# A ternary feed-forward moved into the pairs of the cross-attention before it

## The diff under test

The stage F is dropped as a stage. Its work is cut into eight chunks of 256 tokens and each chunk into steps; a pair of stage A has two steps (half steps), chunk f does what belongs to place `at` in step 4 f + at, and steps 33 to 46 run after the last pair. The loops over the pairs are unrolled in the program of every engine. The quantised tokens are scaled before the first projection and split in two fp32r parts, so the projection has twice the matmuls and its result needs no scaling; the convolution reads that result from PSUM, its middle tap on ScalarE, its side taps on VectorE. SiLU is one instruction for a chunk. Banks of PSUM are handed out anew, and one of the three VectorE copies of the transposed probabilities and the last piece move to ScalarE. Not shown here: buffers, and the old code of F, which goes.

```diff
-CHUNK = 512
+CHUNK = 256
+HID_BUFS = 3
+GROUPS = HT // 2
+FFN_STEPS = 4 * CHUNKS + 15
+def chunk_at(step, at):
+    f, late = divmod(step - at, 4)
+    return [f] if late == 0 and 0 <= f < CHUNKS else []
...
# TensorE
+            def hidden_group(q):
+                f, m = divmod(q, GROUPS)
+                if q:
+                    pe.wait_ge(s.taps_done, 2 * q)
...
+                for n in range(2):
+                    cols = slice((2 * m + n) * P, (2 * m + n) * P + P)
+                    for a in range(KT):
+                        pe.matmul(bank(1, CHUNK, at=n * CHUNK), w1q[:, a, cols], xsT_hi[:, a, :], start=a == 0, stop=False)
+                        mm = pe.matmul(bank(1, CHUNK, at=n * CHUNK), w1q[:, a, cols], xsT_lo[:, a, :], start=False, stop=a == KT - 1)
+                mm.then_inc(s.h_ps, 1)
+            def ffn(step):
+                for m in range(GROUPS):
+                    for f in chunk_at(step, 9 + m):
+                        hidden_group(GROUPS * f + m)
...
+                for f in chunk_at(step, 8):
...
+                    for a in range(KT):
+                        for k in range(TPC):
+                            mm = pe.transpose(bank(3, P, at=a * CHUNK + k * P), xf[k][:, a * P:a * P + P], ident[:, :])
...
+                for f in chunk_at(step, 15):
...
+                    for k in range(TPC):
+                        mm = pe.transpose(bank(3, P, at=k * P), hmax[:, k * P:k * P + P], ident[:, :])
...
+                for f in chunk_at(step, 17):
+                    pe.wait_ge(s.diag_ready, TPC * (f + 1))
+                    for k in range(TPC):
+                        mm = pe.matmul(bank(3, P, at=k * P), ones[:, :], diag[:, k, :], start=True, stop=True)
...
+                for f in chunk_at(step, 18):
+                    pe.wait_ge(s.hq_ready, 2 * (f + 1))
+                    for k in range(TPC):
+                        for j in range(HT):
+                            mm = pe.matmul(bank(3, D, at=k * D), hq[:, j, k * P:k * P + P], w2q[:, j, :], start=j == 0, stop=j == HT - 1)
+                    mm.then_inc(s.o_ps, 1)
...
                 if not first:
                     transpose_xs()
                     project_s()
+                ffn(2 * i)
                 pe.wait_ge(s.probsA_ready, T["probsA"].up())
...
                 if not first:
                     weigh_s()
+                ffn(2 * i + 1)
                 pe.wait_ge(s.attT_ready, T["attT"].up())
...
# ScalarE
+            def centre_taps(q):
+                f, m = divmod(q, GROUPS)
+                act.wait_ge(s.h_ps, q + 1)
+                for n in range(2):
+                    j = 2 * m + n
+                    act.activation(hidden_f[:, f % HID_BUFS, j, :], bank(1, CHUNK, at=n * CHUNK), ACT.Identity,
+                                   bias=convb[:, j:j + 1], scale=convw[:, j, 1:2]).then_inc(s.h_mid, 1)
+            def ffn(step):
...
+                for f in chunk_at(step, 13):
+                    act.wait_ge(s.taps_done, HT * (f + 1))
+                    mine = hidden_f[:, f % HID_BUFS, :, :].rearrange("p j t -> p (j t)")
+                    act.activation(mine, mine, ACT.Silu).then_inc(s.silu_done, 1)
+                    if step < 2 * TILES:
+                        act.activation(reload[:, :], eps[:, :], ACT.Exp)
...
# GpSimd
+            def scale_half(f):
+                g.wait_ge(s.rows_ready, f + 1)
+                for j in range(GROUPS, HT, 2):
+                    mine = hidden_f[:, f % HID_BUFS, j:j + 2, :]
+                    g.tensor_tensor(mine, mine, rowscale[:, None, :].broadcast_to([P, 2, CHUNK]), ALU.mult).then_inc(s.half_scaled, 1)
...
# VectorE
+            def side_taps(q):
+                f, m = divmod(q, GROUPS)
+                v.wait_ge(s.h_mid, 2 * (q + 1))
+                for n in range(2):
+                    j = 2 * m + n
+                    acc, h = by_batch(hidden_f[:, f % HID_BUFS, j, :]), by_batch(bank(1, CHUNK, at=n * CHUNK))
+                    v.scalar_tensor_tensor(acc[:, :, 1:S], h[:, :, 0:S - 1], convw[:, j, 0:1], acc[:, :, 1:S], ALU.mult, ALU.add)\
+                     .then_inc(s.vec_step, 1)
...
+            def ffn(step):
+                for f in chunk_at(step, 8):
+                    rest_of_xf(f)
+                for m in range(GROUPS):
+                    for f in chunk_at(step, 9 + m):
+                        side_taps(GROUPS * f + m)
+                for f in chunk_at(step, 17):
+                    scale_hidden(f)
+                for f in chunk_at(step, 18):
+                    add_ffn(f)
+                for f in chunk_at(step, 15):
+                    hidden_steps(f)
+                for k in range(TPC):
+                    for f in chunk_at(step, 3 + 2 * k):
+                        moments_f(TPC * f + k)
+                    for f in chunk_at(step, 13 + k):
+                        hidden_max(f, k)
+                for f in chunk_at(step, 17):
+                    round_other(f)
+                for k in range(TPC):
+                    for f in chunk_at(step, 4 + 2 * k):
+                        quantise_x(TPC * f + k)
+            def vec_pair_a(i):
+                first, xi = i == 0, x[:, i, :]
+                if not first:
+                    norm_s(x[:, i - 1, :])
+                    ffn(2 * i - 1)
                 v.wait_ge(s.scores_ps, T["scores"].up())
                 v.tensor_reduce(small[:, 0:1], PS[:, 2048:2048 + NK], AX, ALU.max).then_inc(s.vec_step, 1)
...
+                if not first:
                     mask_s()
+                ffn(2 * i)
                 v.wait_ge(s.probsA_ready, T["probsA"].up())
...
+            for step in range(2 * TILES + 1, FFN_STEPS):
+                ffn(step)
+            v.wait_ge(s.x_done, XDONE_F)
```

More of the change, by code:

```diff
@@ L223, in build @@
         work = sb("work", [P, 2, KT * NKP])
-        hq_buf = sb("hq_buf", [P, 2048])
+        hidden_f = sb("hidden_f", [P, HID_BUFS, HT, CHUNK])
+        hq = sb("hq", [P, HT, CHUNK], BF16)
+        xsT_hi = sb("xsT_hi", [P, KT, CHUNK], F32R)
+        xsT_lo = sb("xsT_lo", [P, KT, CHUNK], F32R)
+        xf = [sb(f"xf{n}", [P, D]) for n in range(TPC)]
+        diag = sb("diag", [P, TPC, P])
+        rowscale = sb("rowscale", [P, CHUNK])
+        hmax = sb("hmax", [P, CHUNK])
+        reload = sb("reload", [P, 1])
         attn_ch = sb("attn_ch", [P, KT, P])
-        identb = sb("identb", [P, P], BF16)
         big = sb("big", [P, 4096])
@@ L263, in build, with by_batch @@
         pT_s = work[:, 0, 768:896]
[L265 to L274, removed]
+        x_amax, x_clip, x_inv, x_scale, x_step = (small[:, 8 + TPC * n:8 + TPC * n + TPC] for n in range(5))
+        h_amax, h_clip, h_inv, h_scale, h_step = (small[:, 20 + TPC * n:20 + TPC * n + TPC] for n in range(5))
+        def by_batch(m):
+            return m.rearrange("p (b t) -> p b t", b=BPC)
         qT = sideB[:, 0:256].rearrange("p (k t) -> p k t", k=KT)
@@ L497, in rsqrt @@
                 g.tensor_tensor(rstd[:, 1:2], rstd[:, 0:1], neghalf[:, :], ALU.pow).then_inc(s.ln_rstd, 1)
[L499 to L504, removed]
             def enter(phase, i, first=0):
@@ L512, in leave, with ffn @@
                     t.leave(phase, n, first)
+            def scale_half(f):
[3 more added lines that the diff above has]
+                    g.tensor_tensor(mine, mine, rowscale[:, None, :].broadcast_to([P, 2, CHUNK]), ALU.mult).then_inc(s.half_scaled, 1)
+            def ffn(at):
+                for f in chunk_at(at, 17):
+                    scale_half(f)
+                for _ in chunk_at(at, 3) + chunk_at(at, 5):
+                    rsqrt(mv_f, rstd_f)
             rsqrt()
             rsqrt()
-            with g.Fori(1, TILES - 1) as i:
-                enter("A", i, 1)
+            for i in range(1, TILES + 1):
                 rsqrt(mv_s, rstd_s)
[L519 to L543, removed]
+                ffn(2 * i - 1)
+                if i < TILES - 1:
+                    rsqrt()
+            for at in range(2 * TILES + 1, FFN_STEPS):
+                ffn(at)
             qb = Tally(B=1)
@@ L731, in copy_pT_s, with act_pair_a @@
                 act.wait_ge(s.spT_ps, T["spT"].up())
-                act.copy(pT_s, bank(1, P)).then_inc(s.spT_ready, 1)
-            def act_pair_a(first, last):
+                act.copy(pT_s, bank(2, P, at=384)).then_inc(s.spT_ready, 1)
+            def centre_taps(q):
[8 more added lines that the diff above has]
+                    for f in chunk_at(step, 9 + m):
+                        centre_taps(GROUPS * f + m)
+                for f in chunk_at(step, 8):
+                    act.wait_ge(s.xf_ps, f + 1)
+                    act.copy(xsT_hi[:, :, :].rearrange("p k t -> p (k t)"), bank(3)).then_inc(s.xf_hi_ready, 1)
+                for f in chunk_at(step, 17):
+                    act.wait_ge(s.rows_ps, f + 1)
+                    act.copy(rowscale[:, :], bank(3, CHUNK)).then_inc(s.rows_ready, 1)
+                for f in chunk_at(step, 13):
```

(204 more changed lines are left out.)

138 lines of the change are left out of this document (22 added, 116 removed).

## What the kernel has to compute

```python
x = x + _L0_xattn_ref(_layernorm(x), ctx_1024, Wq, Wk, Wv)
x = x + _L0_attn_ref(_layernorm(x), Wq, Wk, Wv)              # causal, 64 tokens of a batch
x = x + _L0_ffn_ref(_layernorm(x), w1, conv_w, conv_b, w2)   # the part that is moved
x = x + _L1_xattn_ref(...); x = x + _L1_attn_ref(...); x = x + _L1_ffn_ref(...)

def _L0_ffn_ref(x, w1, conv_w, conv_b, w2):
    h = bit_linear(x, w1)                       # 256 -> 1024
    h = depthwise_conv1d(h.transpose(0, 2, 1), conv_w, conv_b)   # 3 taps along the tokens of a batch
    h = jax.nn.silu(h.transpose(0, 2, 1))
    return bit_linear(h, w2)                    # 1024 -> 256
def act_quant(x):                               # per token, in bit_linear
    scale = 127.0 / jnp.clip(jnp.max(jnp.abs(x), axis=-1, keepdims=True), 1e-05)
    return jnp.clip(jnp.round(x * scale), -128, 127) / scale
```

## Baseline

| what | value |
|---|---|
| median of the timed runs | 2910.5 us |
| the profiled execution: its time, its span | 2910.0 us, 2908.3 us |
| busy, share of the span | TensorE 87%, VectorE 59%, ScalarE 46%, GpSimd 31% |
| one pair in stage A, from 90 to 370 us | 20.8 us on average |
| the feed-forward's chunks: first GpSimd instruction of each | 382.1, 443.4, 504.8, 566.2 us |
| last pair's self-attention norm, first norm of stage B written | 367 us, 627 us |

### One profiled run, no edit

How to read it: one execution, slowest core, us unless ns; L and a number is a source line. 1 busy time by engine, 2 the same in 40 slices (tenths; PEclk the granted TensorE clock), 3 DMA queues, 4 the chain that set the end, 5 groups by cost and what they waited for, 6 DMA issues and landing times.

```text
span 2908.3 us, 76158 instructions
## 1 busy us (share of the span) xinstructions
PE 2535.7 (87%) x32240; PEld 2148.8 (74%) x32244; DVE 1727.1 (59%) x2970; ACT 1337.5 (46%) x2130; POOL 907.7 (31%) x910
## 2 busy tenths in 40 slices
PE   6999933318999999999999999999999986999997
PEld 3555511117888888888888888888888864999997
DVE  3434367752465675665665665665666664677775
ACT  1211211114555555555555555555555532555554
POOL 1000023344434434434434434434434401111111
PEclk9999956558999999999999999999999986999999
DMA  8878780001101101101101101101101010666664
GB/s 334 324 309 324 288 262 0 0 18 36 46 25 36 39 28 36 39 28 36 39 28 36 39 28 36 39 28 36 39 28 37 28 49 8 209 205 211 212 204 144
DMA packets 60985, 283.13 MB, mean 97 GB/s; under 512 B 4881, under 2 KB 35986, under 8 KB 46098
## 3 DMA queue, kind: packets, MB, share of 16 engines
q1 hardware_dynamic: 52562, 268.73, 25.6%
q0 software_dynamic: 8160, 10.29, 2.2%
HBM read 247.45 MB, written 33.65 MB: 97 GB/s over the span
## 4 chain that ended last, share of the span: by engine, by line
issue 37%; PE 27%; POOL 21%; DVE 7%; DMA 5%; ACT 3%; POOLq 1%; SPq 0%; ACTq 0%; DVEq 0%
POOL k_lo L561 7%; POOL ctx_lo L569 6%; PE PS L1060 3%; PE PS L1040 3%; PE PS L1428 2%; PE PS L1429 2%; PE PS L1430 2%; POOL qbd_lo L574 2%; DMA unit_raw<-in_experts 2%; PE PS L1352 1%; DMA sum_d<-scaled,xg 1%; PE PS L1188 1%; POOL sideB L588 1%; PE PS L1176 1%; DVE mpart L1696 1%
## 5 line engine op out<-in xcount | busy, mean ns | idle before, releaser
L1696 DVE TENSOR_REDUCE mpart<-PS 128x1 f32<-128x802 f32 (+1 forms) x512 | 484.8, 985 | 254.8 <-PE PS L1176 253.3
L869 ACT ACTIVATE probs<-PS 128x1024 f32<-128x1024 f32 (+1 forms) x416 | 413.4, 1025 | 218.6 <-PE PS L1352 218.6
L569 POOL TENSOR_TENSOR ctx_lo<-ctx_raw,ctx_hi 128x801 fp32r<-128x801 f32 x128 | 223.4, 1756 | 360.8 <-ACT ctx_hi L804 352.3
L561 POOL TENSOR_TENSOR k_lo<-probs,k_hi 128x400 fp32r<-128x400 f32 (+1 forms) x256 | 248.9, 972 | 262.8 <-ACT k_hi L792 262.8
L1352 PE MATMUL PS<-qbd_hi,k_hi 64*128 64x256 f32 (+1 forms) x1664 | 314.0, 374 | 0.0
L1176 PE MATMUL PS<-k_hi,qbd_hi 128*128 128x512 f32 (+2 forms) x1024 | 266.2, 361 | 28.6 <-POOL ctx_lo L569 14.1
L791 ACT COPY probs<-PS 128x400 f32<-128x400 f32 (+1 forms) x256 | 126.3, 493 | 243.0 <-PE PS L1156 213.5
L1163 PE MATMUL PS<-wkv_hi,ctx_hi 128*128 128x256 f32 (+1 forms) x832 | 236.5, 284 | 0.0
L1188 PE MATMUL PS<-probs,vals 128*32 128x64 f32 x13312 | 234.7, 221 | 2.0 <-issue 1.8
L1352 PE MATMUL PS<-qbd_hi,k_lo 64*128 64x256 f32 (+1 forms) x1664 | 235.3, 279 | 0.5 <-issue 0.4
L1352 PE MATMUL PS<-qbd_lo,k_hi 64*128 64x256 f32 (+1 forms) x1664 | 234.7, 279 | 0.0
(11 more groups left out here) (321 smaller groups left out, 6229.6 us busy)
## 6 DMA issues: line engine op xcount, KB each, us to landing
unit_raw<-in_experts SPq DMA_DIRECT2D x46, 1536.0 KB, 6.9
ctxN<-in_ctxN SPq DMA_DIRECT2D x16, 3328.0 KB, 10.7
ctxT<-in_ctxT SPq DMA_DIRECT2D x16, 3204.0 KB, 10.5
ctx_raw<-in_ctxT SPq DMA_DIRECT2D x64, 801.0 KB, 4.5
slots_d<-pad_rows SPq DMA_DIRECT2D x2, 9360.0 KB, 44.8
xg<-slots_d SPq DMA_DIRECT2D x23, 260.0 KB, 2.7
x<-in_x SPq DMA_DIRECT2D x1, 2048.0 KB, 9.8
sum_d<-x SPq DMA_DIRECT2D x1, 2048.0 KB, 13.7
```

The costliest lines, as they stand in the source:

```text
L561: g.tensor_tensor(k_lo[:, n, a, c:c + width], k_raw[p % 2][:, 0:width], k_hi[:, n, a, c:c + width].bitcast(F32), ALU.subtract).then_inc(s. ...
L569: g.tensor_tensor(ctx_lo[:, a, cols], ctx_raw[:, cols], ctx_hi[:, a, cols].bitcast(F32), ALU.subtract).then_inc(s.ctx_lo_ready, 1)
L869: act.activation(probs[rows, t % PROBS, :], PS[rows, 1024 * (t % 2):1024 * (t % 2) + 1024], ACT.Exp).then_inc(s.pr_ready, 1)
L1696: v.tensor_reduce(mpart[:, pair, half:half + 1], PS[:, at:at + width], AX, ALU.max).then_inc(s.mx_red, 1)
```

## Forecast, written ahead of the run

It took TensorE, busy in 92% of a pair, to bound stage A, and VectorE to lead the removed feed-forward. 245 us less 95 us pair growth less 92 us tail saves about 58 us: 2852 us, range 2795 to 2902 us.

## Timing with the edit

New time over old: 0.9546, so faster.

The changed kernel takes 2779.3 us (median, 2777.07 to 2780.52) against 2910.4 us: a ratio of 0.9546, with a 95% interval of 0.9529 to 0.9563. It is 131.1 us faster; 2852 us was forecast.

A forecast was written before the change was run, and what follows sets the result against it.

The forecast's parts named there:

- some 14 us for two pairs: Stage A, TensorE: a chunk adds 9.1 us projection matmuls, 2 us small transposes and matmuls, 3 us output matmuls.
- 95 us over the pairs: Stage A: growth of the pairs from chunk work, taken as 16 us for two pairs in six stretches.
- six stretches: Stage A: the six two-pair stretches said to carry chunk work, at 16 us each, 95 us in all.
- VectorE ahead of the score maximum: Pairs of stage A: some VectorE chunk work precedes the score maximum, so TensorE waits; 16 us taken for two pairs.
- VectorE's share of a chunk: VectorE in the pairs: about 27 us a chunk for side taps, maxima, scaling, rounding, quantised tiles and small steps.
- 25 us free in two pairs: Stage A: VectorE's idle time in two pairs, set against about 27 us of chunk work.
- The tail: Steps 33 to 46, alone after the last pair: 32 us a chunk plus some 28 us, 92 us in all.
- The removed stage: Feed-forward stage, a lone chain led by VectorE: four 512-token chunks at 61.4 us, about 245 us given back.
- two chunks at 32 us in the forecast: Tail: eight groups of alternating projection, middle tap and side taps at about 6.5 us; with heavier half steps 32 us a chunk.
- what follows: End of the tail: SiLU, maxima, scales, rounding and the last output add some 28 us.

## Review

### Why the prediction was wrong

The forecast was right in its way (faster, by laying the feed-forward beside the pairs) and wrong in size: 58 us of gain against 131.1 us measured, and 2779.3 us lies under its range of 2795 to 2902 us.

**The main cause of the gain is the place of the work, and that was shown.** With the new form of the chunks kept and all of them run behind the last pair, the kernel took 2903.2 us, 6 us less than before. The other 124 us come from weaving alone. A chunk of 256 tokens costs 27.2 us behind the pairs, with VectorE busy in 22.0 us of it, and lengthens two pairs by 7.8 us when it stands in them. Against the run with all chunks behind the pairs, the stretch from the last pair's exponential to stage B is 160 us shorter, 5.9 chunks of 27.2 us, and the pairs end 35 us later.

**The step that failed: a chunk adds "some 14 us for two pairs" on TensorE, 95 us over the pairs.** Measured were 6.5 us of TensorE work for two pairs (38.57 to 45.07 us), 7.8 us for two pairs with the waits, where 16 us had been taken, and 33.6 us over all pairs. The step priced a matmul with 256 columns at the mean duration of one, 284 ns. Matmuls that follow each other overlap: in the pairs each lasts 0.28 us and the next begins after 0.12 us, so a group of eight takes 1.14 us and not 2.3 us, and the four groups of a chunk 4.6 us, not 9.1 us. The 16 output matmuls took 1.9 us, not 3 us. With the projection's matmuls doubled, 32 more were 3.49 us. A smaller part of the miss is the count: six stretches at 7.8 us would be 47 us, but the first two pairs that grew did so by only 0.6 us each (exponentials at 121.87, 143.53 and 165.16 us). The trace before had the warning in it, a group and one execution of it in TensorE's timeline:

```profile
L1049 PE MATMUL PS<-ident,big 128*128 128x128 f32 x48 | 6.1, 277 | 3.4 <-ACT big L738 3.4
```

```profile
292.05 1.64 PE L1049 MATMUL PS<-ident,big 128*128 128x128 f32 x13 [0.85 <-ACT big L738]
```

Thirteen transposes of 277 ns each, 3.6 us in sum, stood in 1.64 us.

The Trainium skill has both numbers, on its page "TensorE: Matmul & The Clock Gate": for a bf16 matmul at full clock the section "Single matmul latency" gives (398 + N)/2.4 ns, an estimate of 272 ns for N = 256, and "Back-to-back issue gap" N/2.4 + 2.5 ns for the isolated gap from one to the next, an estimate of 109 ns. The trace agrees for fp32r: 0.28 us and 0.12 us.

**VectorE ahead of the score maximum: right in kind, small in size.** The step reckoned that TensorE would wait for VectorE, and took 16 us for two pairs in all, 14 of them matmuls. In every second pair TensorE does wait longer for the exponential, 1.72 us where it was 0.85 us, and 0.79 us for the rounded hidden values; in the other it waits less (0.32 us), since an added group of matmuls fills the gap. TensorE's idle time grew by 1.3 us for two pairs in all, where 2 us had been added. VectorE's share of a chunk was put at 27 us and is 21.7 us (37.0 us in two pairs with a chunk, 15.3 us in two without); scaling and rounding took 2.6 us in the pairs (1.21, 0.69 and 0.66 us), where 5 us were reckoned. The old code's mean of 790 ns for 512 columns mixed roundings that ran beside GpSimd's scaling (2.77 us for two) with others (0.76 us for two).

**TensorE is not the only bound of a pair.** The step had VectorE with 25 us free in two pairs, for work of 27 us. In sum there was room, but not everywhere. One more VectorE instruction of 2.28 us beside each weighing made two pairs 4.97 us longer, though VectorE was idle for 12.9 of 49.9 us. TensorE's wait for the normalised attention output grew with it from 0.38 to 2.54 us in one of two pairs and from nothing to 1.00 us in the other. With the matmuls of the projection doubled two pairs grew by 2.4 of the 3.5 us. Both engines stand close to the chain that sets the pair.

**The tail was 16 us dearer in the forecast than in the run.** The removed stage was put at 245 us and the new tail at 92 us, 153 us less. From the last exponential to the first instruction of stage B the time fell by 169.0 us. The eight groups of projection and taps behind the last pair, two chunks at 32 us in the forecast, took 49 us from the first matmul to the last side tap (415.90 to 464.93 us), and what follows took 25 us, not 28. By GpSimd's half scalings the last four chunks come 27.2, 18.3 and 17.0 us apart, and VectorE is busy for 19.3, 15.0 and 10.6 us between them: less and less work of other chunks stands beside the last ones. The end of the tail is the serial chain that was expected; VectorE's timeline of the changed kernel shows it waiting for the engines in turn:

```profile
477.53 0.42 DVE L1640 TENSOR_REDUCE small<-PS 128x2 f32<-128x256 f32 x1 [0.78 <-PE PS L1082]
...
480.92 1.23 DVE L1654 TENSOR_TENSOR hidden_f<-hidden_f,rowscale 128x1024 f32<-128x1024 f32 x1 [1.72 <-ACT rowscale L748]
482.18 1.64 DVE L1655 TENSOR_SCALAR hq<-hidden_f 128x1024 bf16<-128x1024 f32 x1
484.97 0.70 DVE L1660 TENSOR_SCALAR hq<-hidden_f 128x1024 bf16<-128x1024 f32 x1 [1.15 <-POOL hidden_f L523]
489.24 0.88 DVE L1667 SCALAR_TENSOR_TENSOR x<-PS,small,x 128x256 f32<-128x256 f32 x2 [3.57 <-PE PS L1093]
```

The sum as measured: 245 - 33.6 - 76 = 135.4 us, the last term being 245 - 169.0. Stage B begins 135.1 us earlier, and 131.1 us are left at the end.

### What to carry to other kernels

Price an added matmul by the distance from one start to the next in a dense run of its kind, not by the mean duration of one; the sum of overlapping durations can be twice the time. When a stage led by one engine is laid beside a stage led by another, what it costs there is what it adds to the leading engine plus what it delays on the chain, and here that was 7.8 us of 27.2 us. An engine's idle share does not say that more fits: cut the work to the gaps, and try one more instruction in a gap before counting on it.

### What the runs showed of the hardware

A 256-column fp32r matmul in a dense run took 0.12 us from start to start at a granted clock of 1.00 (2.4 GHz) and 0.21 us behind the last pair, from 429.1 to 431.0 us, where it was 0.52, close to the lower level of 1.2 GHz.

In the run with more VectorE work, the granted clock in two pairs was 0.97 and not 1.00. In one of the two TensorE waited 2.54 us for VectorE, and the clock over the next 4.4 us was 0.61, a mean between the two levels; behind the wait of 1.00 us in the other it was 1.00. TensorE was idle for 3.2 us more in two pairs, and the same matmuls took 1.8 us longer, so the added waits cost more than themselves.

VectorE's normalisation of 128x256 took 0.41 us in most pairs, 1.36 us where GpSimd was scaling a chunk at that moment, and 6.08 us beside a GpSimd memset of 6.02 us at the start of stage B:

```profile
491.86 6.08 DVE L1529 TENSOR_SCALAR xn<-x,mv,rstd 128x256 f32<-128x256 f32 x1 [1.00 <-POOL rstd L508]
```

The rounding of 1024 columns took 0.69 us in the pairs and 1.64 us beside GpSimd's scaling of the last chunk. The page "SBUF — State Buffer" of the Trainium skill, section "SBUF: two separate sides", says that VectorE in a two-port mode and GpSimd share a pair of ports, which one of them holds for a whole instruction while the other is blocked. That fits the durations; no run here took the GpSimd instruction away, and whether these instructions run in such a mode is not shown.
